# A recurrent layer on one core: copying the first transposed half between the output weights' low halves

### What is the reference?

```python
proj = xn @ in_proj_w.T                      # 1024 x 512 -> gate, x, B, C, dt
hBC = silu(conv(hBC))                        # four taps along the sequence, per channel
x, Bm, Cm = split(hBC)
dt = softplus(dt + dt_bias); A_dt = -exp(A_log) * dt
for c in chunks of 128:                      # per head
    M = (Cm @ Bm.T) * exp(segment_sum(A_dt)) # lower triangle
    y = M @ (x * dt) + exp(cumsum(A_dt)) * (Cm @ state)
    state = decay * state + (B_decay).T @ (x * dt)
y = (y + D * x); y = y * rsqrt(mean(y * y) + eps) * norm_w * silu(gate)
out = hidden + (y @ out_proj_w.T) * silu(ffn(xn))
```

### What was edited?

VectorE's `split_wo` is given the list of low halves to make. In the second unit of a half group it makes two, then copies the first transposed half (`take_xb(t, 0)`), then makes the other two; in all other units the copy stays where it was, behind `next_state`.

```diff
-            def split_wo(g, hg):
-
-                for i in range(TH):
+            def split_wo(g, hg, tiles):
+
+                for i in tiles:
                     ge(dve, s_wohi, At(g, 2 * TH, hg * TH + i + 1))
                     dve.scalar_tensor_tensor(out=wo_lo[:, i], in0=wo_raw[:, i, 0:DIM],
...
+                    before = conv_before(g, u)
                     if u % C == 1:
-                        split_wo(g, u // C)
+                        split_wo(g, u // C, (0, 1))
+                        for t in before:
+                            take_xb(t, 0)
+                        split_wo(g, u // C, (2, 3))
                     if not (is_last(g) and u == UNITS - 1):
                         decayed_c(g, u + 1)
                         clamp(g, u + 1)
                     add_skip(g, u)
                     gate_of(g, u)
                     next_state(g, u)
-                    before = conv_before(g, u)
-                    for t in before:
-                        take_xb(t, 0)
+                    if u % C != 1:
+                        for t in before:
+                            take_xb(t, 0)
```

### What does the profiler show before the change?

The page is one execution under the profiler, slowest core; times in us unless marked ns, Lnnn a source line. Parts: engine busy times, 40 slices in busy tenths (PEclk is TensorE's granted clock), DMA queues, the critical chain, the costliest instruction groups (busy, mean ns, idle before and its releaser), DMA issues. The chain is left out here.

```text
span 1889.1 us, 29042 instructions
## 1 busy us (share of the span) xinstructions
PE 1756.0 (93%) x10246; PEld 1332.4 (71%) x10372; DVE 1401.6 (74%) x1590; ACT 1169.9 (62%) x1528; POOL 1249.1 (66%) x1238
## 2 busy tenths in 40 slices
PE   6788999999999999999998999999999999999895
PEld 4566777677776767767776777767777677767674
DVE  7767785977868776777859778687877778687654
ACT  4356665767566666656757666666766666666552
POOL 5327676677657776676767776577766777577563
PEclk9899999999999999999999999999999999999898
DMA  3335444444445444454354444444444543454331
GB/s 114 106 118 171 131 136 143 144 152 142 135 137 164 147 144 145 130 161 142 132 147 149 150 129 143 141 153 147 155 135 130 171 147 125 138 193 155 114 113 67
DMA packets 214867, 264.14 MB, mean 140 GB/s; under 512 B 17377, under 2 KB 153697, under 8 KB 214724
## 3 DMA queue, kind: packets, MB, share of 16 engines
q1 hardware_dynamic: 214724, 262.28, 44.6%
HBM read 190.01 MB, written 72.22 MB: 139 GB/s over the span
## 5 line engine op out<-in xcount | busy, mean ns | idle before, releaser
L1218 PE MATMUL pa<-xn_hi,w_hi 128*128 128x512 f32 x1160 | 499.4, 431 | 12.5 <-ACT sg_out L758 9.6
L1218 PE MATMUL pa<-xn_lo,w_hi 128*128 128x512 f32 x1160 | 466.9, 402 | 0.0
L1218 PE MATMUL pa<-xn_hi,w_lo 128*128 128x512 f32 x1160 | 466.1, 402 | 0.0
L958 DVE SCALAR_TENSOR_TENSOR cv<-raw,w_par,cv 128x1023 f32<-128x1023 f32 (+2 forms) x240 | 364.5, 1519 | 66.7 <-ACT cv L767 58.3
L600 POOL TENSOR_TENSOR w_lo<-w_raw,w_hi 128x512 fp32r<-128x512 f32 x144 | 206.4, 1434 | 232.9 <-issue 126.8
L647 POOL TENSOR_TENSOR yg_lo<-yg,yg_hi 128x512 fp32r<-128x512 f32 x128 | 206.7, 1615 | 185.5 <-ACT yg_hi L798 185.5
L1218 PEld LDWEIGHTS pa<-xn_hi,w_hi 128*128 128x128 f32 x1160 | 225.9, 195 | 63.2 <-issue 15.9
L1218 PEld LDWEIGHTS pa<-xn_hi,w_lo 128*128 128x128 f32 x1160 | 223.2, 192 | 54.6
L1218 PEld LDWEIGHTS pa<-xn_lo,w_hi 128*128 128x128 f32 x1160 | 224.6, 194 | 48.1 <-issue 0.2
L752 ACT ACTIVATE raw<-pa 128x512 f32<-128x512 f32 x160 | 93.1, 593 | 266.1 <-PE pa L1218 265.9
L623 POOL TENSOR_TENSOR xdt<-x_tm,tm 128x512 f32<-128x512 f32 x128 | 134.7, 1053 | 144.4 <-PE p_y L1273 90.2
(11 more groups left out here) (201 smaller groups left out, 3270.0 us busy)
## 6 DMA issues: line engine op xcount, KB each, us to landing
sgx_in<-sgx_d SPq DMA_DIRECT2D x128, 512.0 KB, 3.7
eb<-e_d SPq DMA_DIRECT2D x112, 512.0 KB, 4.2
w_raw<-w_in SPq DMA_DIRECT2D x145, 260.0 KB, 4.0
sgx_d<-sg_out SPq DMA_DIRECT2D x68, 512.0 KB, 5.6
sgx_d<-cv SPq DMA_DIRECT2D x60, 512.0 KB, 3.5
wo_raw<-w_out SPq DMA_DIRECT2D x16, 1032.0 KB, 6.0
acc<-hidden SPq DMA_DIRECT2D x4, 512.0 KB, 5.2
seg_r<-seg_d SPq DMA_DIRECT2D x128, 6.0 KB
```

The lines of the kernel that those rows point to most:

```text
L958: dve.scalar_tensor_tensor(out=cv[:, j:L], in0=raw[:, 0:L - j], scalar=w_par[:, t.slot, 3 - j:4 - j], in1=cv[:, j:L], op0=ALU.mult, op1=AL ...
L1218: ins = pe.matmul(out, a, b, start=first and i == 0, stop=last and i == n - 1)
```

### How long did it take before?

| what | value |
|---|---|
| median of three runs | 1892.52 us (1890.63 to 1893.08) |
| profiled execution | 1890.77 us, span 1889.1 us |
| TensorE matmul busy | 1756.0 us, 93% |
| VectorE busy | 1401.6 us, 74% |
| GpSimd busy | 1249.1 us, 66% |
| ScalarE busy | 1169.9 us, 62% |
| TensorE's transposes (L1242) held by VectorE's x copies (L970) | 45.7 us, 18 times, longest 4.8 us |

### Did it help?

Faster: a run takes 1.6% less time than it did.

The kernel takes 1860.1 us with the change (median of four runs, 1858.22 to 1862.07) against 1891.58 us for the kernel before (four runs, 1882.69 to 1893.08). The ratio is 0.9843, 95% interval 0.9824 to 0.9861: some 31 us off.

What follows compares the result with a forecast made beforehand. The prediction took TensorE to be held by VectorE's late copy, then by the masked product, and VectorE to bound the unit at 467 us. A gain of 32 us less 14 gave 18 us off: 1874 us, between 1862 and 1884.

Steps and rivals of the forecast that it cites:

- The path: In a half group's second unit, the earlier copy frees TensorE's held bank; the masked product limits next, about 4 us gained.
- The first term: In units like that at 366 us, about 4 of TensorE's 4.62 us idle stay gained, 8 times: 32 us.
- The second term: In units like that at 467 us, VectorE loses 2 us waiting for transposes, 7 times: 14 us; TensorE's pause comes back.
- The way to a slower kernel: TensorE's 366 us unit gain all lost behind masked product and later copies, 14 us paid: 1907 us; slower, chance 0.05.

### Why was the prediction right in direction and too high by 14 us?

The main cause of the measured gain: in the second unit of each first half group (u = 1), VectorE copied the first transposed half only after all its other work, and TensorE stood still before the second half for about 4.6 us, eight times; with the copy between the low halves the pause is about 1.4 us, and TensorE no longer falls to 1.2 GHz behind it. With the copy moved in that unit alone the kernel took 1852.77 us against 1890.25, and the units behind it gained 39.9 us in the trace, 5.0 a group. The move in the second unit of each second half group (u = 9) is a cost: alone it made the kernel slower, 1896.77 us (ratio 1.0031, 1.0015 to 1.0048). Gains and losses by unit are read from the start of VectorE's skip addition in each unit, before and after.

The forecast added two terms, a gain of 8 times 4 us in the first kind of unit and a loss of 7 times 2 us in the second. Measured are a gain of 40.3 us and a loss of 5.8 us; both terms erred to the same side by about 8 us. Both had left out TensorE's granted clock behind the pauses.

- **The path: right.** The forecast named the held bank, VectorE arriving without a wait in the first kind of unit, the masked product (for which VectorE reads the bank that TensorE writes next) as the next limit, and VectorE's later idle time as the room for the gain. The trace shows the copy at 367.49 us directly behind the second low half, a new pause of 1.35 us that the masked product ends, and no idle time before the next clamp, where 4.83 us stood. One reading was off without effect: the output projection ended at 372.0 us, not near 372.4; the masked product bound the gain, not this end.
- **The first term, 8 times 4 us: too small.** It measured 8 times 5.0 us. Two things were mis-sized. The forecast took the masked product as unmoved; it started 7.5 us behind the first transposes instead of 8.0 (374.32 less 366.86, against 376.50 less 368.51), as VectorE's four low halves took less time (4.26 us in two pairs, 4.69 before; why is open). And one unit was read for all eight: its granted clock behind the pause was 0.66 in 5 us, and it gained 4.7 us; the other two at 0.66 gained 4.7 us too, but four showed 0.50 or 0.51 and one 0.54, and of these five, four gained 5.1 to 5.8 us (the first group's 4.4). Filling the pauses of the kernel before with 16 matmuls that nothing needs, with VectorE's order unchanged, brought 2.0 us a group here by itself. So about 2 of the 5.0 us can be put down to the clock; the other 3 agree with the shorter pause (4.6 less 1.4 is 3.2), which no run had by itself.
- **The second term, 7 times 2 us lost: right in sign, too large.** The forecast lost VectorE's wait in full, and put the end of TensorE's pause at nothing, because the pause would come back behind later work. VectorE's wait came as forecast (2.27 us in the unit read, 12.7 us in seven), and most of it was lost: with the copy behind the fourth low half, where VectorE waited 0.5 us in all, the kernel took 1836.48 us and units 8 to 12 of the first seven groups gained 5.0 us instead of losing 5.8, so 12.2 us of waiting cost 10.8. The step that failed is the other one, that ending the pause is worth nothing: it was worth about 5 us. TensorE's idle time did come back (2.49 us as four pauses, 3.3 us together, in the unit read), but not the low clock. In four of the seven units TensorE had fallen to 1.2 GHz behind its old pause of 2.5 to 3.8 us, which the forecast could not see in the unit that it read, where the granted clock was 1.00. Filling the old pauses, with VectorE's order unchanged, gave 4.9 us in these units, about the same. The net loss was 5.8 us in the trace, and the move alone cost 2.8 to 9.1 us.
- **The way to a slower kernel: did not come.** It had the first gain taken back in full behind the masked product; the skip additions of units 2 to 7 show the gain kept from one to the next.

The sum by the measured terms is 40 less 6, 34 us, less about 2 us elsewhere in the span: 32 us between the two profiled executions (1889.1 less 1856.9), and 31 us between the medians. Of the 1836.48 us with the copy behind the fourth low half, about 6 us of the gain come from the last group behind unit 7, where that edit moves nothing.

On the clock, the traces show a granted clock of 0.50 to 0.66 in the 5 us behind all eight pauses of about 4.6 us, and 1.00 behind the same eight when extra matmuls left 1.0 to 1.5 us of each. The Trainium skill, "TensorE: Matmul & The Clock Gate", section "HAM oscillation — how this bites in real kernels", says of a matmul kernel that a long wait for data between two bursts of matmuls has TensorE throttled again, so that the next burst starts at the slow level. The traces agree for these pauses, whose wait was for a copy.

### What carries over to other kernels?

In this kernel a copy that frees the bank for another engine's next write paid best at the first place in its engine's order where the data was just ready: later, the writer stood still; earlier, the copier did. That place differed between units that look alike (between the second and third low half in one, where no later place among the low halves was run, and behind the fourth in the other), so each is read in the trace by setting the end of the producer against the start of the consumer. When a term is multiplied by a count, read several of the instances, with the granted clock behind each pause, before one of them stands for all. A pause that is taken away and comes back in smaller pieces can still pay, by the clock behind it (about 5 us here).

### What did the runs show that was not expected?

- Needless work made the kernel faster. 184 extra matmuls in pauses that ended no earlier took it from 1890.25 to 1870.82 us (ratio 0.9905, 0.9876 to 0.9933), through the granted clock behind the pauses (the units behind them gained 20.8 us in the trace).
- Pauses of the same length were not followed by the same clock. In the kernel before, pauses of 2.49 us in the same unit of different groups were followed by a granted clock of 0.71 or 0.72 (three times) or 1.00 (twice) in the next 5 us.
- A stretch that the edit doesn't touch changed level as well: the 7 us behind a wait for split weights in the last group ran at 0.56 before (a wait of 3.49 us), at 0.54 with the change (3.37 us) and at 1.00 with the copy behind the fourth low half (2.03 us). The length of the wait does not settle it: with the copy moved in the first kind of unit alone, the same 2.03 us were followed by 0.76. A difference of a few us between two single traces can come from such a stretch.
